# A four-layer graph network on one core: store layout, node pipeline and one loop's TensorE order

### What is the reference?

```
for gnn in (L0, L1, L2, L3):
    h = relu(layernorm(x))
    x = x + gnn(h, ...)
# in each gnn
s    = linear_skip(h)                  # skip row of each node
e    = linear_node(h)[src]             # layer 2 gathers by dst
w    = act(edge_features @ W1) @ W2    # silu, in layer 2 relu
m    = products of w, e and the edge's attributes
agg  = segment_sum(m, dst)             # layer 2 sums by src
out  = c1 * s + c2 * linear_out(agg)   # layer 2 gates it, layer 3 uses cos and sin of an angle
```

### What was edited?

It has these parts. Layer 2's loop issues `edge_f2` of the odd unit behind `tfeat` and `edge_f1`, with one wait for S per pair. HT gets rows of 320 floats; layers 0 and 3 store node and skip row in one transfer of 320 floats (HW), layers 1 and 2 store 160 of them; the indices that address HT are multiplied by HR = 2, and the last stage reads layer 3's skip rows from HT. Layer 2's skip rows are stored by SP for the first SPN = 45 tiles, between its loads of table chunks, and by ACT for the rest. Layer 3 has buffers of its own, and SP's first loads of its loop are spread among the stores. LAG is 8, and norm is done one step earlier and ahead of the node part. Skip rows are loaded in groups of four tiles into four buffers. Layer 2's node step has two matmuls of 192 columns where there were four. The clear for layer 0 is done in 51 pieces inside the first stage. DVE no longer waits for layer 3's stores before it prepares the first units. Eight scatters fewer are placed before layer 0 and before layer 1, and sixteen more before layer 2. Two semaphores are merged into others.

The diff, cut to its core:

```diff
--- before.py
+++ after.py
-SB0, SB1 = 174, 104
+SB0, SB1, SB2 = 166, 96, 120
...
-BLK, LAG = 4, 10
+assert SB0 + 2 * SLOOP + SB1 + SB2 == EC and EC % CHA == 0
+BLK, LAG = 4, 8
+HR, HW, SPN = 2, (320, 160, 160, 320), 45
 PL0 = 7
-NEV, SKB = 5, 8
+NEV, SKB, NSK = 5, 4, 4
...
-        HT = nc.dram_tensor("HT", (NPAD, D), F32).ap()
+        HT = nc.dram_tensor("HT", (NPAD * HR, D), F32).ap()
+        HTR = HT.rearrange("(n a) d -> n (a d)", a=HR)
...
+        EV3 = [WK[0:BN, 5848 + i * 352:6200 + i * 352] for i in range(NEV)]
+        EVL = [EV0, EV1, EV2, EV3]
+        SK = [WK[0:BN, o:o + SKB * 192].rearrange("p (j d) -> p j d", j=SKB) for o in (3328, 4096, 4864, 7616)]
...
-            eng.dma_start(HT[htile(ln, j), :], ev[:, 0:160]).then_inc(sm, 16)
-            if ln >= 2:
-                k = 192 if ln == 2 else 160
-                eng.dma_start(SC[htile(ln, j), 0:k], ev[:, 160:160 + k]).then_inc(sm, 16)
+            eng.dma_start(HTR[htile(ln, j), 0:HW[ln]], ev[:, 0:HW[ln]]).then_inc(sm, 16)
+
+        def store_skip(eng, j):
+            eng.wait_ge(s_ev, 2 * NB + j + 1)
+            eng.dma_start(SC[htile(2, j), :], EVL[2][j % NEV][:, 160:352]).then_inc(s_hd[j % NEV], 16)
...
-                    for u in range(8):
-                        load(0, u)
                     for j in range(NB):
                         store(eng, 3, j)
+                        if j % 3 == 2 and j < 24:
+                            load(0, j // 3)
...
-                    rest_b(2)
+                    eng.wait_ge(s_le, 2)
+                    j = 0
+                    for x, (c, m) in enumerate(BCH[2][2:]):
+                        while j < min(8 * x - 3, SPN):
+                            store_skip(eng, j)
+                            j += 1
+                        eng.wait_ge(s_free, k - 1)
+                        rows_b(stageM[k % 2], c, m, s_stg[k % 2])
+                        k += 1
+                    for j in range(j, SPN):
+                        store_skip(eng, j)
...
-                eng.tensor_copy(st[:, :, SRCC:SRCC + 1].bitcast(I32), keyB[:, sl].unsqueeze(2)).then_inc(s_prep, 1)
+                eng.tensor_scalar(st[:, :, SRCC:SRCC + 1].bitcast(I32), keyB[:, sl].unsqueeze(2), float(HR), None, ALU.mult)\
...
-                    skip_rows(0)
-                    skip_rows(1)
+                    for q in range(NSK):
+                        skip_rows(q)
                     m = p["nch"] * BN
                     for j in range(NB):
                         eng.wait_ge(s_oo, l * NB + j + 1)
                         x = eng.memset(ACC[:, j * m:(j + 1) * m], 0.0)
-                        if j and j % SKB == 0 and j + SKB < NB:
+                        if j and j % SKB == 0 and j + (NSK - 1) * SKB < NB:
                             eng.wait_ge(s_o, j)
-                            skip_rows(j // SKB + 1)
+                            skip_rows(j // SKB + NSK - 1)
...
-                        eng.matmul(o[:, 0:64], t[0:64, 0, 0:BN], WS[2][:, 0:64], start=True, stop=True)
-                        eng.matmul(o[:, 160:256], t[0:64, 0, 0:BN], WS[2][:, 64:160], start=True, stop=True)
-                        eng.matmul(o[:, 64:160], t[0:96, 1, 0:BN], KV[2][:, 0:96], start=True, stop=True)
-                        m = eng.matmul(o[:, 256:352], t[0:96, 1, 0:BN], KV[2][:, 96:192], start=True, stop=True)
+                        s2 = o[:, 0:320].rearrange("p (a f) -> p a f", a=2)[:, :, 0:96]
+                        v2 = o[:, 64:448].rearrange("p (a f) -> p a f", a=2)[:, :, 0:96]
+                        eng.matmul(s2, t[0:64, 0, 0:BN], WS[2][:, :], start=True, stop=True)
+                        m = eng.matmul(v2, t[0:96, 1, 0:BN], KV[2][:, :], start=True, stop=True)
...
-                    eng.wait_ge(e.S, i * 8 + (g + 1))
+                    if l != 2 or isinstance(i, int) or q == 0:
+                        eng.wait_ge(e.S, i * 8 + (g + 1 if l != 2 or isinstance(i, int) else g + 2))
...
-                            edge_f2(i, u + 1, 2)
+                            if l == 3:
+                                edge_f2(i, u + 1, 2)
                             tfeat(i, u, 6)
                             tfeat(i, u + 1, 6)
                             edge_f1(i, u, 4)
                             edge_f1(i, u + 1, 4)
+                            if l == 2:
+                                edge_f2(i, u + 1, 2)
...
+                def first(j):
+                    if j == 0:
+                        eng.wait_ge(s_ws, 1)
+                        eng.wait_ge(s_px[0], 16)
+                        eng.wait_ge(s_px[1], 16)
+                        eng.wait_ge(s_wz, 6)
+                    m = LAYERS[0]["nch"] * BN
...
+                    if lo is None and t < NB:
+                        first(t)
...
+                            if ln == 2 and n - 2 >= SPN:
+                                store_skip(eng, n - 2)
...
-            eng.wait_ge(s_px[0], 16)
-            eng.wait_ge(s_px[1], 16)
-            eng.wait_ge(s_wz, 5)
-            m = NB * LAYERS[0]["nch"] * BN
-            eng.activation(ACC[:, 0:m], ZERO[:, :].to_broadcast([128, m]), ACT.Copy).then_inc(s_az, 1)
...
+                        k = ended(lo, t - 1)
+                        if k is not None:
+                            norm(k)
...
-                        k = ended(lo, t - 2)
-                        if k is not None:
-                            norm(k)
...
-                    for x in range(NEV):
-                        eng.wait_ge(s_hd[x], all_stored(l)[x])
                     if l == 3:
                         v(eng.memset(twf[:, 0:576], 0.0))
                         w_()
+                    else:
+                        for x in range(NEV):
+                            eng.wait_ge(s_hd[x], all_stored(l)[x])
```

More of the change, by code:

```diff
@@ L40 @@
 NMIN, NMAX = 26, 31
-assert SB0 + 2 * SLOOP + 2 * SB1 == EC and EC % CHA == 0
-BLK, LAG = 4, 10
+assert SB0 + 2 * SLOOP + SB1 + SB2 == EC and EC % CHA == 0
+BLK, LAG = 4, 8
+HR, HW, SPN = 2, (320, 160, 160, 320), 45
 PL0 = 7
-NEV, SKB = 5, 8
+NEV, SKB, NSK = 5, 4, 4
 EARLY = 38
@@ L233, in program @@
         EV2 = [WK[0:BN, 3328 + i * 352:3680 + i * 352] for i in range(3)] + EV1[3:]
-        EVL = [EV0, EV1, EV2, EV2]
-        SK = [WK[0:BN, 4480 + i * SKB * 192:4480 + (i + 1) * SKB * 192].rearrange("p (j d) -> p j d", j=SKB) for i in range(2)]
+        EV3 = [WK[0:BN, 5848 + i * 352:6200 + i * 352] for i in range(NEV)]
+        EVL = [EV0, EV1, EV2, EV3]
+        SK = [WK[0:BN, o:o + SKB * 192].rearrange("p (j d) -> p j d", j=SKB) for o in (3328, 4096, 4864, 7616)]
         OUTB = WK[0:BN, 0:NB * 161].rearrange("p (j d) -> p j d", j=NB)
@@ L279, in program @@
         s_oo, s_xo, s_wz, s_wo, s_ox, s_tl = (sem(n) for n in ("s_oo", "s_xo", "s_wz", "s_wo", "s_ox", "s_tl"))
-        s_sk, s_ske, s_skl = [sem(f"s_sk{i}") for i in range(2)], sem("s_ske"), sem("s_skl")
+        s_sk, s_ske, s_skl = [sem(f"s_sk{i}") for i in range(NSK)], sem("s_ske"), sem("s_skl")
         s_o, s_sg, s_hz = sem("s_o"), sem("s_sg"), sem("s_hz")
@@ L325, in program @@
         loads += [(RW3s, w["L1_gnn_Ws_l3"]), (RW3v, w["L1_gnn_Wv_l3"])]
-        loads += [(WS[2][:, 0:64], w["L2_gnn_W_nl0"]), (WS[2][:, 64:160], w["L2_gnn_W_skip0"])]
+        loads += [(WS[2][:, 0:64], w["L2_gnn_W_nl0"]), (WS[2][:, 96:192], w["L2_gnn_W_skip0"])]
         kron(2, 0, 0, w["L2_gnn_W_nl1"])
@@ L378, in stored @@
             k = j % NEV
-            return 16 * sum((2 if x >= 2 else 1) * sum(1 for y in range(j if x == ln else NB) if y % NEV == k)
+            return 16 * sum((2 if x == 2 else 1) * sum(1 for y in range(j if x == ln else NB) if y % NEV == k)
                             for x in range(ln + 1))
         def all_stored(ln):
-            return [16 * sum((2 if x >= 2 else 1) * sum(1 for y in range(NB) if y % NEV == k) for x in range(ln + 1))
+            return [16 * sum((2 if x == 2 else 1) * sum(1 for y in range(NB) if y % NEV == k) for x in range(ln + 1))
                     for k in range(NEV)]
@@ L709, in _ @@
             eng.wait_ge(s_cf, 1)
-            eng.matmul(psO[2][:, 0:1], ONE, CF, start=True, stop=True).then_inc(s_cg, 1)
+            eng.matmul(psO[2][:, 0:1], ONE, CF, start=True, stop=True).then_inc(s_cp, 1)
             for b in range(NKEYS):
@@ L1028, in clear @@
                     m = LAYERS[lo]["nch"] * BN
+                    x = eng.activation(ACC[:, j * m:(j + 1) * m], ZERO[:, :].to_broadcast([128, m]), ACT.Copy)
+                    if j == NB - 1:
+                        x.then_inc(s_az, 1)
+                def first(j):
[3 more added lines that the diff above has]
+                        eng.wait_ge(s_px[1], 16)
+                        eng.wait_ge(s_wz, 6)
+                    m = LAYERS[0]["nch"] * BN
                     x = eng.activation(ACC[:, j * m:(j + 1) * m], ZERO[:, :].to_broadcast([128, m]), ACT.Copy)
@@ L1466, in xout @@
                     elif lo == 2:
```

(4 more changed lines are left out.)

34 lines of the change are left out of this document (18 added, 16 removed).

### Where does the old version spend its time?

One profiled execution on the slowest core, in us unless ns is written; L12 is line 12 of the kernel. 1 busy time (PEld: TensorE's weight loads), 2 busy tenths in 40 slices (PEclk: granted clock), 3 DMA queues, 4 the chain that ended last, 5 costly groups with the idle time before them and its releaser, 6 DMA issues. The chain is left out here.

```text
span 5989.5 us, 143148 instructions
## 1 busy us (share of the span) xinstructions
PE 4822.9 (81%) x37273; PEld 4177.6 (70%) x37273; DVE 4638.0 (77%) x14217; ACT 3745.9 (63%) x13000; POOL 4110.4 (69%) x4263
## 2 busy tenths in 40 slices
PE   0078787777888888888889899999999778888886
PEld 0047777777777777777777688888888657777775
DVE  9947777777777777777776499999999569999996
ACT  0046666666665666666665477777777568888884
POOL 1677777777777777777777377777776247777772
PEclk9999999999998999999999799999999889999998
DMA  6432222222233222222233233232222223333322
GB/s 193 115 83 72 76 76 75 75 75 75 75 82 81 74 75 75 74 75 75 75 82 78 76 82 82 81 82 80 82 81 76 71 71 84 85 84 85 82 80 62
DMA packets 599937, 488.43 MB, mean 82 GB/s; under 512 B 308280, under 2 KB 526134, under 8 KB 599447
## 3 DMA queue, kind: packets, MB, share of 16 engines
q0 software_dynamic: 195056, 322.11, 19.6%
q1 hardware_dynamic: 366138, 137.90, 9.7%
q10 hardware_dynamic: 38637, 27.25, 1.5%
HBM read 410.81 MB, written 75.56 MB: 81 GB/s over the span
## 5 line engine op out<-in xcount | busy, mean ns | idle before, releaser
L896 PE MATMUL PS<-WK 128*128 128x123 f32 (+1 forms) x21632 | 2685.5, 283 | 236.0 <-ACT WK L1136 225.8
L896 PEld LDWEIGHTS PS<-WK 128*128 128x128 f32 (+1 forms) x21632 | 2563.4, 196 | 424.6 <-ACT WK L1136 317.8
L1136 ACT ACTIVATE WK<-WK 128x64 f32<-128x64 f32 x9984 | 2470.9, 336 | 308.3 <-DVE WK L1601 303.1
L657 POOL DMA_INDIRECT WK<-HT,WK x2080 | 2022.5, 972 | 809.8 <-issue 705.3
L657 POOL DMA_INDIRECT ACC<-HT,WK x832 | 799.1, 960 | 253.4 <-issue 242.7
L576 POOL DMA_INDIRECT TB<-WK x718 | 716.8, 998 | 245.0 <-issue 232.7
L1105 ACT ACTIVATE WK<-PS 100x512 f32<-100x512 f32 x420 | 246.6, 587 | 690.7 <-PE PS L863 684.1
L880 PE MATMUL PS<-F,WK 100*128 100x192 f32 x3360 | 659.0, 340 | 13.8 <-DVE WK L1619 7.0
L880 PEld LDWEIGHTS PS<-F,WK 100*128 100x128 f32 x3360 | 541.9, 192 | 73.8 <-DVE WK L1619 49.5
L885 PE MATMUL PS<-F,WK 64*128 64x224 f32 (+1 forms) x3360 | 413.2, 365 | 172.1 <-DVE WK L1619 137.7
L657 POOL DMA_INDIRECT WOA<-HT,WK x416 | 426.2, 1024 | 175.2 <-issue 118.9
(11 more groups left out here) (234 smaller groups left out, 6562.9 us busy)
## 6 DMA issues: line engine op xcount, KB each, us to landing
WK<-TA SPq DMA_DIRECT2D x638, 72.0 KB, 1.8
WK<-HT,WK POOLq DMA_INDIRECT x2080
WK<-TB SPq DMA_DIRECT2D x214, 144.0 KB, 2.2
WK<-in_ea SPq DMA_DIRECT2D x23, 612.0 KB
TA<-WK POOLq DMA_DIRECT2D x23, 612.0 KB, 7.4
ACC<-HT,WK POOLq DMA_INDIRECT x832
WK<-in_eb SPq DMA_DIRECT2D x400, 32.0 KB
HT<-WK ACTq DMA_DIRECT2D x153, 76.9 KB
```

The costliest lines, as they stand in the source:

```text
L657: eng.indirect_dma_start(out=GB[l][u % 4][:, t, :], out_offset=None, in_=HT[:, :], in_offset=bass.IndirectOffsetOnAxis(ap=idx[:, t, vc:vc ...
L896: m = eng.matmul(psA[q][0:ch, k * BN:(k + 1) * BN], ms[:, t, k * ch:(k + 1) * ch], OH[q][:, t, :], start=(t == 0), stop=(t == G - 1))
L1136: m = eng.activation(m4[:, t, 96 + vb * c:160 + vb * c], m4[:, t, 96:160] if l == 2 else TW[l][q][:, t, :], ACT.Copy, scale=tb[:, t, y1 + ...
```

### How long did it take before?

| what | value |
|---|---|
| median of three runs | 5998.83 us |
| profiled execution, own time | 5991.33 us |
| its span | 5989.5 us |
| busy: PE, DVE, POOL, ACT | 4822.9, 4638.0, 4110.4, 3745.9 us |
| mean granted TensorE clock | 0.96 |
| queue 0 (POOL), 1 (SP), 10 (ACT): packets | 195056, 366138, 38637 |
| shares in the chain that ended last | PE 18%, DVE 8%, DMA 4%, ACT 4%, POOL 2% |
| gathers to WK, L657 | 2080, 2022.5 us busy |

### What did the forecast say?

Bounds: PE's waits for DVE, then ACT, in layer 2's loop; stores filling three DMA engines between layers 2 and 3. Terms −15, −41, −7, +15, +5, −3 sum to −46: 5945 or 5953, said 5949 us; 5930 to 5970 at 50%, range 5908 to 5984.

### Did it help?

Change in run time: -0.72%.

The changed kernel takes 5949.99 us (median of four runs, 5945.06 to 5958.73) against 5996.42 us before (four runs), a ratio of 0.9928 with a 95% interval of 0.9915 to 0.9941. The forecast was 5949 us. The span of the profiled execution fell from 5989.5 to 5946.4 us, 43.1 us.

What follows compares the result with a forecast made beforehand.

Steps and rivals of the forecast that it cites:

- rival 1: Stores of layers 0 and 3: wide packets cost by their bytes; −6 us in all, 5985 us; chance 14%.
- Layer 2's order of TensorE: Layer 2's loop: moving the odd unit's f2 behind tfeat and f1 removes PE's 0.32 us wait for DVE; −15 us.
- The ring: Layer 2's loop: cycle from odd A through DVE, ACT and even A to odd A, 11.50 us per pair, taken as 11.54.
- by PE alone: Layer 2's loop: lower bound if only PE limits it, 11.37 us per pair, −33 us.
- The wide packet: Node and skip row in one store, layers 0 and 3: a 1280-byte packet costs 57 ns, between 34.4 and 68.8.
- rival 2: Stores of layers 0 and 3: wide packets nearly free; −79 us in all, 5916 us; chance 17%.
- Stage before layer 0: Before loop 0: wide stores add work, so the loop's start hangs on stores at 454 instead of the clear; +15 us.
- Norm one step earlier: Between layers 0 and 1: two norm instructions stand ahead of DVE's L1395, some 0.4 us per block; +5 us (0 to +8).
- DVE's −7: Start of layer 3: DVE prepares without waiting for the stores, done when they land; −7 us (0 to −9).
- The term of −41: Stage between layers 2 and 3: one wide store per tile and a shorter first skip load, ending at 4800 instead of 4842.3.
- PE, not DVE, is the bound here: Stage between layers 2 and 3: the moved norm waits for ACT's root, but PE's 2.44 us per tile sets the pace.
- Rival 4: Stage before layer 0: stores saturate three engines and hold up POOL and SP; +58 us there, 6009 us total; chance 7%.

Runs made afterwards that it cites:

- relu run: Changed kernel with ACT's order in layer 2's loop altered, relu of f1's result ahead of w: 5909.46 us, 0.9857 of the kernel before.
- run with the late norm: Changed kernel with LAG 10 and norm back behind the statistics, two steps later: 5939.89 us, 0.9911 of the kernel before.
- run with split stores: Changed kernel with each store of 123 rows issued as two, 112 and 11 rows: 5900.78 us, 0.9836 of the kernel before.
- the same swap: Relu put ahead of w in ACT's order of layer 2's loop: 5909.46 us on the changed kernel, 6055.74 us on the kernel before.

### Why was the prediction right, point by point?

- *Time.* 5949 was forecast, 5950 measured; the span fell 43.1 us where the sum said 46. In part that is luck: two terms were off by 6 and 11 us with opposite signs. The sum for rival 1 was wrong too: −6 us leads to 5989 and not to 5985, outside the stated range.
- *Layer 2's order of TensorE* (−15, measured −21.2). The mechanism is shown by undoing it. That the loop would then hang on ACT behind w is shown by the even A's wait for ACT in every second pair, and by the relu run. The ring gave 11.54 and 11.48 was measured. The bound "by PE alone", 11.37, was wrong, PE's sum is 11.11.
- *The wide packet* (57 ns forecast, 54 measured by the same formula). This estimate, from the slope between 640 and 4355 bytes, carried both large terms. Rival 1 (68.8 ns) and rival 2 (34.4 ns) are out.
- *Stage before layer 0* (+15; +16.6 with loop 0). The stores end the stage, as forecast. The path was read in part wrongly: the loop waits for POOL, and POOL for loads that SP issues only when the stores have landed. In the kernel before POOL's scatter at 439.23 followed DVE's cast by 0.3 us, so both readings gave the same number. The rates were off both ways: ACT issued the stores 2.56 us apart up to 420 us where 2.75 was forecast, then, while POOL's scatters ran on to 437.8, 2.7 us apart where 2.15 was.
- *Norm one step earlier between layers 0 and 1* (+5; +5.6 with loop 1). The block of four tiles took 8.82 us instead of 8.45, which makes 4.4 us over 12 blocks, and the run with the late norm had 8.45 again. PE's wait for L1426 rose from 0.31 to 0.58 us per block, DVE now has the norm ahead of it:

```profile
1802.77 0.18 DVE L1415 RECIPROCAL RS<-VE 123x4 f32<-123x4 f32 x1
```

```profile
1803.68 0.14 PEld L761 LDWEIGHTS PS<-ident,WK 123*128 123x128 f32 x1 [0.58 <-DVE WK L1426]
```

- *Between layers 1 and 2* (−3, measured −5.2). PE waits 17.20 us for stores at the end, more than the 11.38 of the earlier trace rows. The run with split stores, 20.4 us shorter here, shows that stores were the bound; no run separates the parts of the −5.2:

```profile
3423.26 1.97 PE L862 MATMUL PS<-ident,WK 128*64 128x128 f32 x16 [17.20 <-DMA SC<-WK]
```

- *Stage 2 to 3 with the start of layer 3* (−48, measured −37.3 with loop 3). DVE's −7 was right: f2 followed the last landing by 3.85 us instead of 10.95. The term of −41 was mis-sized, and the part of it that failed is the tail. The last landing was forecast 152.1 us after the stage's start and came at 162.6. The last output step was only 0.7 us late. From its end to the last store's issue went 18.7 us instead of 14, and that store took 9.10 us to land where 2.5 to 6 were counted, for the three engines were full again behind tiles 2.05 us apart.
- *Two errors that cancelled in that term.* The step "PE, not DVE, is the bound here", with LAG at 0, failed: the chain through ACT's table loads set 10.29 us per block instead of 9.76, some 4 us over the steps that the sum counted. But the step at 4702.27 is the 17th and not the 16th by the trace, which put 2.4 us too many into the sum; together with the 2 us added for LAG this hid the slower pace. The first load took 12.11 us and not 9.7; in the six other runs with the same load that the chain shows it took 10.1 to 11.4, so half the bytes took 54 to 65% of the time.
- *The slow side.* Rival 4 needed full engines past 480 us. The three engines did hold up SP, and through SP's loads POOL, as it said, but the stage ended at 454.

### What carries over to other kernels?

Look at the factors of a transfer's row count before anything else in a stage that waits for DMA: 123 rows kept three engines full while the other thirteen had room, and two transfers of 112 and 11 rows gave as much as a change with ten parts. Where an engine-bound chain goes through two engines with hand-written orders, change both orders together, and ask of each moved instruction what is queued behind it: the same swap gave −39 us in the changed kernel and +58 us in the one before, where PE had its old order. A loop's start is the arrival of the engine that holds the loop, not the first instruction of the one that waits.

### What did the runs show of the hardware?

- The time of a store's packet grew with its length, but less than in proportion: 35 ns for 640 bytes, 54 ns for 1280, both from 330 to 420 us.
- Three full DMA engines held up other queues as well: with the wide stores SP took 18.26 us instead of 12.68 to issue the same 16 small transfers (12.36 with the wide stores split), and POOL waited 21.6 us for SP's loads. POOL's scatters before loop 0 ended at 437.8 instead of 432.6 us, though there were eight fewer and each took no longer.
- A change of function between root and sigmoid cost ACT 1.28 us each way, hidden with LAG 10 and on the path with LAG 8.
- The granted clock differed between runs of the same instructions at the same place. In the ten us from 30 us after the start of stage 2 to 3 it was 1.00 in the changed kernel and 0.50 in the relu run, which leaves this stage alone, and PE's 16th output step came at 43.6 and 48.9 us.
